# The head of a recurrent stage: unread products, an earlier sigmoid table, another order of halving and transposing

## What was changed

After the identity is made TensorE executes 13 products of the identity with itself into a PSUM bank that nothing reads before it is overwritten, and 4 more behind the first transposes. ScalarE does one sigmoid of a constant ahead of everything else, halves the first weight, then x, and then the other three weights. VectorE makes the low half of x before it prepares the biases. The second batch's `high` and `low` stand in the fourth unit instead of the third, and its transposes behind the attention's product of weights instead of ahead of it.

```diff
--- before.py
+++ after.py
@@ -130,7 +130,7 @@
         st.sem(n) for n in ("ld_wa", "ld_wv", "ld_bias", "ld_bout", "ld_wout"))
     xn0_ready, x0T_mm, x0Th_ready, x0Tl_ready, mhalf_set = (
         st.sem(n) for n in ("xn0_ready", "x0T_mm", "x0Th_ready", "x0Tl_ready", "mhalf_set"))
-    dve_chain, ident_set, ident_ready = st.sem("dve_chain"), st.sem("ident_set"), st.sem("ident_ready")
+    dve_chain, ident_set, ident_ready, table_set = (st.sem(n) for n in ("dve_chain", "ident_set", "ident_ready", "table_set"))
     ve_ready, root_ready, nbias_ready = st.sem("ve_ready"), st.sem("root_ready"), st.sem("nbias_ready")
     half_ready, offset_ready = st.sem("half_ready"), st.sem("offset_ready")
     wh_ready, wl_pool, wl_dve = st.sem("wh_ready"), st.sem("wl_pool"), st.sem("wl_dve")
@@ -150,6 +150,8 @@
     LATE = BATCH * 2 * DC - 2
     LASTU = BATCH * 2 * DC - 1
     UNITS = 2 * DC
+    READ = 3
+    DENSE = 13
 
     def pieces_at(n):
 
@@ -245,7 +247,10 @@
         act.dma_start(bias[:], d["gate_bias"]).then_inc(ld_bias, 16)
         act.dma_start(w[:, 2], d[GATES[2]].rearrange("(k p) n -> p k n", p=P)).then_inc(ld_w[2], 16)
         act.dma_start(bout[:], d["b_out"].partition_broadcast(P)).then_inc(ld_bout, 16)
-        for m in range(2):
+        act.wait_ge(mhalf_set, 1)
+        act.activation(nmean[:, 0:1], mhalf[:], ACT.Sigmoid).then_inc(table_set, 1)
+
+        def weight_high(m):
             act.wait_ge(ld_w[m], 16)
             act.activation(wh[:, m], w[:, m], ACT.Copy).then_inc(wh_ready, 1)
 
@@ -270,12 +275,12 @@
             if tiles[-1] == TPB - 1:
                 last.then_inc(xn_ready, 1)
 
+        weight_high(0)
         for k in range(DC):
             act.wait_ge(x0T_mm, k + 1)
             act.activation(xTh[:, 0, k], pT[:, k], ACT.Copy).then_inc(x0Th_ready, 1)
-        for m in range(2, 4):
-            act.wait_ge(ld_w[m], 16)
-            act.activation(wh[:, m], w[:, m], ACT.Copy).then_inc(wh_ready, 1)
+        for m in range(1, 4):
+            weight_high(m)
         act.wait_ge(ld_bias, 16)
         act.wait_ge(nbias_ready, 1)
         for b in range(BATCH):
@@ -285,7 +290,7 @@
                     act.wait_ge(ld_piece[i % RAW], 16 * (i // RAW + 1))
                     _, raw, hi, _ = pieces[i]
                     act.activation(hi, raw(i % RAW), ACT.Copy).then_inc(piece_hi, 1)
-                if u == 2 and b + 1 < BATCH or n == LASTU - 2:
+                if n == READ or u == 2 and 1 <= b < BATCH - 1 or n == LASTU - 2:
                     high(b + 1)
                 act.wait_ge(proj_mm, 2 * n + 1)
                 if n >= ZB:
@@ -354,6 +359,8 @@
 
         def variances(b):
 
+            if b == 2:
+                dve.wait_ge(table_set, 1)
             dve.wait_ge(ld_x[b], 16)
             moments(range(b * TPB, (b + 1) * TPB), mv1, stats)
             if b >= 2:
@@ -375,13 +382,13 @@
             dve.tensor_scalar(xn[:, 0, t], x_all[:, t], mv1[:, t, 0:1], rstd[:, t:t + 1],
                               ALU.subtract, ALU.mult).then_inc(xn0_ready, 1)
         weight_low(0)
-        dve.wait_ge(ld_bias, 16)
-        dve.tensor_scalar(nbias[:], bias[:], -1.0, None, ALU.mult).then_inc(nbias_ready, 1)
-        dve.tensor_scalar(bias_half[:], bias[:], 0.5, None, ALU.add).then_inc(half_ready, 1)
         for k in range(DC):
             dve.wait_ge(x0Th_ready, k + 1)
             dve.tensor_tensor(xTl[:, 0, k], pT[:, k], xTh[:, 0, k].bitcast(F32), ALU.subtract)\
                 .then_inc(x0Tl_ready, 1)
+        dve.wait_ge(ld_bias, 16)
+        dve.tensor_scalar(nbias[:], bias[:], -1.0, None, ALU.mult).then_inc(nbias_ready, 1)
+        dve.tensor_scalar(bias_half[:], bias[:], 0.5, None, ALU.add).then_inc(half_ready, 1)
         variances(1)
         weight_low(2)
         normalise(1)
@@ -514,8 +521,15 @@
                     ((Mh[:, k, c * P:(c + 1) * P], Ml[:, k, c * P:(c + 1) * P]), (xTh[:, 0, k], xTl[:, 0, k]))
                     for k in range(DC)]).then_inc(q0_mm, 1)
 
+        def dense(count):
+
+            for _ in range(count):
+                pe.matmul(pP[:, 3, 0:P], ident[:], ident[:], start=True, stop=True)
+
         pe.wait_ge(ident_ready, 1)
+        dense(DENSE)
         first_transposes()
+        dense(UNITS)
         for b in range(BATCH):
             if b >= 1:
                 pe.wait_ge(xTl_ready, b)
@@ -540,10 +554,10 @@
                 split_products(pe, pP[:, n % 4], [
                     ((wh[:, 2 * way + m, k, cols], wl[:, 2 * way + m, k, cols]),
                      (xTh[:, b % 2, k], xTl[:, b % 2, k])) for k in range(DC)]).then_inc(proj_mm, 1)
+                if n == UNITS:
+                    attention_weights()
                 if j == (UNITS if b + 1 < BATCH else 1):
                     transposes(b + 1)
-                if n == UNITS:
-                    attention_weights()
                 if j >= UNITS and b >= 1:
                     output(b - 1, j - UNITS)
                 if b == BATCH - 1 and j == 2 * UNITS - 2:
```

## The computation

```python
def _min_gru(x, Wz, bz, Wh, bh):
    k = x @ Wz + bz
    log_z = -softplus(-k)
    log_coeffs = -softplus(k)
    log_tilde_h = _log_g(x @ Wh + bh)      # g(v) = v + 0.5 for v >= 0, else sigmoid(v)
    a_star = cumsum(log_coeffs, axis=1)
    log_h = a_star + _logcumsumexp(log_z + log_tilde_h - a_star, axis=1)
    return exp(log_h)
...
out_fwd = _min_gru(x, Wz_f, bz_f, Wh_f, bh_f)
out_bwd = _min_gru(flip(x, axis=1), Wz_b, bz_b, Wh_b, bh_b)
return concatenate([out_fwd, out_bwd], axis=2) @ W_out + b_out
...
x = x + _L0_attn_ref(_layernorm(x), ...)
```

## Baseline

| | us |
|---|---|
| median of 3 runs (lowest to highest) | 416.8 (416.44 to 419.18) |
| the profiled execution: its own time / its span | 418.28 / 416.4 |
| TensorE busy | 396.5 (95%) |
| VectorE busy | 296.9 (71%) |
| ScalarE busy | 243.7 (59%) |
| GpSimd busy | 215.9 (52%) |

### Its profile

How to read it: one execution, slowest core, us unless ns; L and a number is a source line. 1 busy time by engine, 2 the same in 40 slices (tenths; PEclk the granted TensorE clock), 3 DMA queues, 4 the chain that set the end, 5 groups by cost and what they waited for, 6 DMA issues and landing times. The chain is left out here.

```text
span 416.4 us, 7868 instructions
## 1 busy us (share of the span) xinstructions
PE 396.5 (95%) x2569; PEld 366.5 (88%) x2569; DVE 296.9 (71%) x1104; ACT 243.7 (59%) x535; POOL 215.9 (52%) x208
## 2 busy tenths in 40 slices
PE   1999999999999999999999999999999979999877
PEld 1788888899899999999999999999778979999766
DVE  4889677786466676457575555565785998899996
ACT  3687759354465655456574534444566878677362
POOL 2588999764253224334333212000147777889994
PEclk9999999999999999999999999999999987999999
DMA  7800223004422222221232100000100000000101
GB/s 229 291 0 3 76 56 100 9 5 126 108 67 64 55 80 76 60 78 53 58 96 58 54 2 2 0 2 0 28 1 2 0 3 1 27 26 28 41 25 65
DMA packets 19992, 21.38 MB, mean 51 GB/s; under 512 B 3180, under 2 KB 16624, under 8 KB 19952
## 3 DMA queue, kind: packets, MB, share of 16 engines
q1 hardware_dynamic: 18832, 19.96, 16.4%
q10 hardware_dynamic: 1120, 0.92, 0.7%
HBM read 18.78 MB, written 2.10 MB: 50 GB/s over the span
## 5 line engine op out<-in xcount | busy, mean ns | idle before, releaser
L847 DVE TENSOR_TENSOR att_pTl<-context_pR,att_pTh 128x512 fp32r<-128x512 f32 x64 | 37.4, 586 | 26.4 <-ACT att_pTh L759 26.2
L1191 POOL TENSOR_TENSOR ffn_prod<-ffn_first,ffn_near 128x1024 f32<-128x1024 f32 (+1 forms) x29 | 54.1, 1884 | 2.1 <-DVE ffn_first L1591 2.1
L866 DVE TENSOR_REDUCE att_mx<-keep_pQ 128x1 f32<-128x402 f32 x64 | 35.3, 567 | 24.2 <-PE keep_pQ L77 24.2
L759 ACT ACTIVATE att_pTh<-context_pR 128x512 fp32r<-128x512 f32 x64 | 32.4, 516 | 9.8 <-PE context_pR L1018 9.0
L1743 PE MATMUL ffn_pT<-keep_ident,ffn_prod 128*128 128x128 f32 x240 | 31.9, 291 | 6.2 <-POOL ffn_prod L1191 3.7
L1743 PEld LDWEIGHTS ffn_pT<-keep_ident,ffn_prod 128*128 128x128 f32 x240 | 30.0, 153 | 8.6 <-DVE ffn_hT L1622 4.8
L223 POOL TENSOR_TENSOR gru_z<-gru_z,gru_g 128x512 f32<-128x512 f32 x16 | 28.8, 1799 | 7.9 <-DVE gru_g L428 7.9
L1018 PE MATMUL context_pR<-keep_ident,att_prob 128*128 128x128 f32 (+1 forms) x208 | 32.8, 272 | 0.0
L984 PE MATMUL context_pA<-context_cNh,att_pTh 128*128 128x256 f32 (+1 forms) x104 | 31.4, 302 | 0.9 <-DVE att_pTl L847 0.9
L984 PE MATMUL context_pA<-att_cNh,att_pTh 128*128 128x256 f32 (+1 forms) x104 | 31.1, 299 | 0.0
L1553 DVE MAX8 ffn_top<-ffn_e 128x8 f32<-128x32 f32 x256 | 29.2, 177 | 0.4 <-ACT ffn_e L1359 0.2
(11 more groups left out here) (326 smaller groups left out, 1297.3 us busy)
## 6 DMA issues: line engine op xcount, KB each, us to landing
keep_raw<-in_ctxT SPq DMA_DIRECT2D x24, 256.0 KB, 2.6
keep_raw<-in_ctx SPq DMA_DIRECT2D x24, 256.0 KB, 2.8
out<-keep_x SPq DMA_DIRECT2D x16, 128.0 KB, 1.7
keep_x<-in_x SPq DMA_DIRECT2D x3, 512.0 KB, 9.9
gru_wout<-in_W_out SPq DMA_DIRECT2D x1, 512.0 KB, 8.0
keep_raw<-in_fWq SPq DMA_DIRECT2D x2, 256.0 KB
keep_raw<-in_ctxT SPq DMA_DIRECT2D x8, 32.5 KB, 4.1
keep_raw<-in_ctx SPq DMA_DIRECT2D x4, 65.0 KB
```

Source lines behind the costliest of these rows:

```text
L759: act.activation(to, bank, ACT.Copy).then_inc(bank_high, 1)
L847: dve.tensor_tensor(to, bank, half(it, 0, n)[0].bitcast(F32), ALU.subtract).then_inc(bank_free, 1)
L866: last = dve.tensor_reduce(mx[:, h, j:j + 1], pS[:, j, 0:min(SPANS[j][1], CTX) - SPANS[j][0]], AX.X, ALU.max)
L1191: return eng.tensor_tensor(prod[:, i % PB, a:b].rearrange("p h (i j) -> p h i j", j=KEYS), (factor if factor is not None else first[:, n % ...
```

## On the chip

Run time went up by 1.5%.

The changed kernel is slower: 423.06 us in the median (422.36 to 424.38, 6 runs), against 416.52 us (416.09 to 419.18, 6 runs) for the kernel before. The ratio is 1.0146, 95% interval 1.0122 to 1.0169, or some 6 us. The profiled execution has a span of 422.3 us against 416.4, 5.9 us more, and that is what the traces have to account for. Other executions of the kernel before have spans from 414.4 to 417.1 us, so differences of well under 1 us between two of them say nothing.

What follows compares the result with a forecast made beforehand. The prediction took TensorE to bound the recurrent stage. With the second batch starting at 27.5 us against 26.2 and nothing behind giving that back, it summed 416.8 + 1.2 = 418.0 us, range 415.2 to 419.8.

Steps and rivals of the forecast that it cites:

- the start of the second batch: TensorE's first product of the second batch: forecast at 27.5 us, against 26.2 before, so 1.3 us later.
- TensorE bounds the stage: Recurrent stage: TensorE waits for almost nothing after its first products, so the end moves by as much as the start.
- the head wins 1 to 1.5 us: Head: the first batch's later projections run 1 to 1.5 us earlier, ending near 24.9 instead of 26.2 us.
- the later halving eats this gain: Second batch's x, halved behind half the third batch's normalisation: TensorE stands still some 2.5 us, starting 1.3 us later.
- four terms: Second batch's start: 24.7 + 1.09 (two tiles) + 1.08 (high parts) + 0.65 (last low part) = 27.5 us.
- the clock would hold: Ahead of the second batch: TensorE keeps its full clock through a standstill of some 2.5 us.
- a case of 7 in 100: Ahead of the second batch: the standstill also costs TensorE its full clock; slower by over 1%, chance 0.07.

## Looking back

### Why the prediction was wrong

The forecast was 418.0 us, 1.2 us slower, from 415.2 to 419.8. The kernel took 423.06 us, 6.5 more than before in the medians (ratio 1.0146). Two steps of the forecast failed: the start of the second batch was put too early, and TensorE's full clock was taken to hold. The main cause of the slowdown is the second batch's halving of x, moved one unit later, behind ScalarE's wait for the third batch's offset. That move alone, made in the kernel before, gave 424.59 us, against 417.77 us for the kernel before in the same series of runs (ratio 1.0167), and the changed kernel with the move undone gave 416.41 us in that series (ratio 0.9974). TensorE stood still for 4.34 us ahead of the second batch, and in the standstill its granted clock fell to 0.50.

- **That TensorE bounds the stage, so a later start is carried to the end: right.** The third batch's transposes came 5.83 us later and the span grew by 5.9 us; in four variants of the two kernels the span, too, moved with these transposes within 1 us.
- **That the head wins 1 to 1.5 us: right in direction and near in size, in part by luck.** The first batch's last product started 1.55 us sooner. The parts that the trace shows are one table load of 1.28 us fewer ahead of the first gate's sigmoid, products at full pace from the second projection on, and x halved 0.96 us sooner (the forecast had 0.5). But some 0.8 us of the 1.55 is scatter of the kernel before: in another profiled execution of the same head the products reached full pace 1.9 us sooner (13.44 for 15.38 us) and the first batch's last product started 0.82 us sooner. With the later halving taken out, the rest of the change made the kernel 0.26% faster (interval 0.11 to 0.42%), some 1.1 us. How much each of the parts brings was not tried.
- **That the later halving eats this gain through ScalarE's order: right in its mechanism, too small in its size.** The forecast start of the second batch was 27.5 us, from four terms: the normalisation's start at 24.7 us, its two tiles, the two pieces of the high half, and one piece of the low half. It was 29.16. The third batch's offset was to come 0.7 us sooner and the normalisation began only 0.2 us sooner (25.24 for 25.43), since GpSimd's product for the offset took 0.60 us and not 0.20. This 0.4 us came with the move itself: VectorE, with the low half gone from the third unit, was already at the scan beside which that product runs long, and with the move undone the product took 0.20 us. ScalarE's copy of Mh, a product of weights for the attention, stands in between; its 0.48 us, from its start to the next one's, were left out of the sum. And VectorE's part was counted as one piece of 0.65 us behind ScalarE's last, while its program waits for both pieces of the high half and then makes both, 1.29 us. These are 0.5 + 0.5 + 0.6 us, the whole difference. The later start was thus worth 2.95 us and not 1.3 (of which the forecast's sum added only 1.2). With the halving put ahead of the normalisation in the same unit, the standstill was 1.62 us instead of 4.34 and the kernel stood level with the one before (ratio 1.0013, interval 0.9995 to 1.0031), which shows that ScalarE's order carried most of the standstill.
- **That the clock would hold: wrong, and this is the other half.** The forecast set the standstill at 2.5 us and the loss of the full clock aside, as a case of 7 in 100 outside the sum; that case came. The standstill was 4.34 us, the clock fell during it, and products that take 0.39 us took 0.63 for some 5.7 us: 2.88 us of the 5.83. With 16 unread products in the standstill the second batch started as late (28.98 us) but at full pace, and the kernel took 420.47 us against 417.77 (ratio 1.0075), so about half of the loss was the clock's.

The two errors are not independent: with the start at the forecast 27.5 us and the measured end of the first batch the standstill would have been near 2.7 us, and a run with one of 1.62 us kept its clock. Where between 1.62 and 4.2 us it would have been lost, no run shows.

### What to carry to other kernels

When an operation moves in an engine's order, write down every instruction that now stands ahead of it, with its wait and its time, and read from the code whether the consumer takes it in pieces or only whole; here three missed pieces of 0.5 to 0.6 us made 1.6 us. An operation that feeds the bounding engine is paid twice when it is late: once as standstill, and once more as slow products where the standstill is long enough for the clock to fall. A gain at the head is kept only if the next hand-over was not already near its limit: this one had 1.0 us to spare (the low half was ready at 25.2 us for a start at 26.21). And where a profile of the kernel before gives the starting point, a second execution of it tells how much of a gain of 1 us is scatter; here that was 0.8 us at the head.

### What the hardware did that was not expected

- **The clock can fall after the work has come back.** In the kernel before with the later halving alone, TensorE stood still for 4.22 us, its first two products were fast, and only then came slow ones; the granted clock was 1.00 from 29 to 30 us, 0.75 in the next us and 0.50 in the next. In the changed kernel, with a standstill of 4.34 us, it fell while the engine was still idle. The slow stretch was 3.3 us in the one and 5.7 in the other.
- **The granted clock in the records did not fit the products at the start of the program.** In the kernel before the view shows 1.00 from 0 to 15 us, but from 13 to 14.7 us products of 512 columns took 0.63 us, as they do where 0.50 is shown in the changed kernel. In another execution of the same head they took 0.39 us from 13.44 us on, under the same 1.00. "TensorE: Matmul & The Clock Gate" of the Trainium skill, in its section "What's actually happening", names 1.2 GHz as the level that an idle engine has by default. The durations agree with that (0.63 us against 0.39 at full pace), and the record of the clock doesn't.
- **One of GpSimd's smallest instructions stretches to the end of VectorE's scan.** The 128x4 product for the offset took 0.20 us before and 0.60 us in the changed kernel, where it ended as VectorE's scan ended (25.20 against 23.99 + 1.22 = 25.21 us). This instruction stands four times in each of the six profiled kernels. In the ten cases in which it started early in a running scan it took 0.60 or 0.82 to 0.84 us and ended within 0.02 us of the scan's end. It took 0.20 us in the fourteen others: eight with no scan running, six in the last 0.2 us of one. That the scan holds it up is the likely reading; no run changed the scan alone.
